# A pre-norm decoder layer on one core: float16 halves for the values and probabilities of cross-attention, a new order of steps in self-attention, and the feed-forward's first tiles inside cross-attention's last group

## The chip, the cores and the metric

The kernel is one launch on one core of a Trainium2 chip. Its five engines are TensorE (PE in the rows, with PEld for its weight loads), VectorE (DVE), ScalarE (ACT), GpSimd (POOL) and SyncE (SP), which only issues transfers here. The metric is the device time of one launch in microseconds (us); lower is better. Every engine runs its own instructions strictly in the order in which the kernel lists them, and waits where a semaphore has not reached its value.

## The reference, cut to what matters

The input x has 32 sequences of 64 tokens with 512 features: 2048 tokens, handled as 16 tiles of 128 rows. Three sub-layers follow each other, each on the layer norm of the residual.

```python
x = x + self_attention(layernorm(x))        # 32 heads of 16, 8 key/value heads, rope, causal mask
x = x + cross_attention(layernorm(x), ctx)  # 32 query heads of 128, 8 key/value heads, rope, mask by batch
x = x + ffn(layernorm(x))                   # gate and up 512 -> 1792 (int4 with group scales), silu, down

# cross-attention
q = rope(layernorm(x) @ Wq)                 # (B, 64, 32 heads, 128)
k = rope(ctx @ Wk); v = ctx @ Wv            # (B, 64, 8 heads, 128), each serves 4 query heads
attn = softmax(mask(q @ k.T / sqrt(128)))
x = (attn @ v) @ Wo
```

## The kernel before, in words

There are four stages, each a block with a barrier at its end: setup (`build`, to about 60 us of the profiled execution), self-attention together with the keys and values of cross-attention (`self_attention_and_keys_values`, to about 665), cross-attention (`cross_attention`, to about 1589), feed-forward (`feed_forward`, to the end).

Large products are float32 split into a high and a low part, three matmuls of 512 columns for each of four slices of the contraction (`split3`, L114 to L116: x_h w_h, x_h w_l, x_l w_h). One such product is 12 matmuls.

**Self-attention.** One turn works on a group of four tiles, so there are four turns. A turn is cut into 16 units, one for each block of heads; what each engine does in a unit, and in which order, is set by one list, `steps`, which a loop over the units fills. `unit(kind, lag)` puts one step in every unit, `put(kind, places)` puts the few others in the units that the tables name (`LN`, `PROJ`, `KEY`, `VALUE` and so on). All engines go through the same list and take what is theirs, so the order of the calls of `unit` and `put` is the order within a unit. A unit of TensorE is: transpose the exponentials of one block (`turn`), multiply with the values (`pv`), the scores of a later block (`score`), then one to three of the others: a transpose of a normalised tile (`lnT`), a query projection (`proj`), a key or value product of the context (`ck`, `cv`), a part of the output projection (`dense`, `y`). These others share three PSUM banks, `psQ`, in a ring: `last_reads` makes each wait until the product three uses ahead has been read by the step that `readers` names. VectorE reads most of them. The value product is read by ScalarE alone (`cv_out`, L838), which copies it as float32 for a store to `v_scratch`. The low halves of the queries after rope (`rope_lo`, L921) are four VectorE instructions in a row, for the four heads of a block, and stand near the head of the unit, ahead of `lnT_out`, `turn`, `norm`, `ck_out` and `proj_out`.

**Cross-attention.** Eight turns, one for each key/value head, of four groups of four tiles. `section` lists the steps of one group: N normalises the probabilities (GpSimd, L1369), T transposes them on TensorE (L1257) and ScalarE copies them to SBUF as float32 (`pt`, L1335), PV multiplies them with the values (L1268, float32, two row halves b of 64 partitions, two tiles t each), Y is the output projection, q, rope and S are the queries, their rope and the scores of the next group. In the last group of the last turn the steps of a next group fall away. After each Y of the last turn VectorE adds the residual (L1421) and takes the statistics of the tile for the feed-forward's norm (L1424, L1009).

**Feed-forward.** After the barrier come 1/sqrt of all 16 variances (`Rstd`), then the first weights, and 16 tiles normalised, transposed and split (`Normalise`: `ln` on VectorE, `lnT` on TensorE and ScalarE, `ln_lo` on VectorE), mixed with the first two gate and up products (`gu`, L1595 and L1596). The steady part starts after tile 15.

## Time and profile before

| | us |
|---|---|
| runs (3) | 1974.63, 1975.15, 1982.47; median 1975.15 |
| the profiled execution | 1984.56, with a span of 1982.8 |
| TensorE busy | 1796.9 (91%) |
| VectorE, ScalarE, GpSimd busy | 1173.6, 1117.9, 859.7 |
| mean granted clock of TensorE | 0.944 of full speed |

The profile gives busy time for each engine, the clock that TensorE was granted, the chain of waits, and every instruction with its start, its duration and what ended the idle time ahead of it. A duration of a matmul has the length of the pipeline in it; what a stream of matmuls costs is the distance of their starts.

### The profile page before, as it was taken

How to read it: one execution, taken by the hardware profiler on the slowest of the kernel's cores; microseconds unless marked ns; L12 is line 12 of the kernel's file. 1: busy time of each engine (PE TensorE's matmuls, PEld its weight loads, DVE VectorE, ACT ScalarE, POOL GpSimd, SP SyncE). 2: the span in 40 equal slices, each digit the busy share in tenths (PEclk: the TensorE clock that was granted, in tenths of full speed). 3: DMA queues.
4: the chain of work that ended last, by engine and by line, in shares of the span. 5: the costliest groups of instructions: out<-in, count | busy, mean ns of one | idle time of the engine just before them, and what ended most of it. 6: DMA issues, size and time to landing. Idle time of an engine off the chain costs nothing. (4 is left out here: it accounts for less than half of the span.)

```text
span 1982.8 us, 36021 instructions
## 1 busy us (share of the span) xinstructions
PE 1796.9 (91%) x12048; PEld 1335.4 (67%) x12048; DVE 1173.6 (59%) x1873; ACT 1117.9 (56%) x2844; POOL 859.7 (43%) x662
## 2 busy tenths in 40 slices
PE   4579889879898689999999999999999969999998
PEld 3367667667676467777777777777777735555555
DVE  6345555564554455545555555555456568877786
ACT  2355656556554255656556655566555456666664
POOL 0225325335234144544445444554435326666664
PEclk9679899899898899999999999999999979999999
DMA  6122212222222210201111111102010021111102
GB/s 239 41 76 91 97 59 88 92 70 77 89 75 95 87 33 22 64 11 48 37 42 42 32 42 42 42 11 63 21 42 23 0 87 42 43 42 42 42 0 86
DMA packets 101543, 113.00 MB, mean 57 GB/s; under 512 B 11969, under 2 KB 69953, under 8 KB 100801
## 3 DMA queue, kind: packets, MB, share of 16 engines
q1 hardware_dynamic: 96448, 110.18, 17.5%
q10 hardware_dynamic: 4992, 1.48, 0.3%
q8 instruction: 61, 1.00, 0.2%
q14 instruction: 42, 0.34, 0.1%
HBM read 87.52 MB, written 24.12 MB: 56 GB/s over the span
## 5 line engine op out<-in xcount | busy, mean ns | idle before, releaser
L1328 ACT ACTIVATE pr_x<-psX,mx_x 128x64 f32<-128x64 f32 x512 | 152.9, 325 | 220.3 <-DVE mx_x L1401 220.3
L1369 POOL TENSOR_TENSOR pr_x<-pr_x,rinv_x 128x512 f32<-128x512 f32 x64 | 66.9, 1046 | 401.7 <-DVE rinv_x L1407 401.7
L114 PE MATMUL psX<-xtx_h,wq_h 128*128 128x512 f32 x512 | 213.9, 418 | 3.9 <-issue 3.9
L1360 POOL TENSOR_TENSOR swx<-swx,sinx 128x512 f32<-128x512 f32 x128 | 173.6, 1357 | 93.7 <-ACT swx L1311 91.8
L114 PE MATMUL psX<-wo_h,ot_h 128*128 128x512 f32 x512 | 206.1, 403 | 0.0
L115 PE MATMUL psX<-xtx_l,wq_h 128*128 128x512 f32 x512 | 201.6, 394 | 0.0
L116 PE MATMUL psX<-xtx_h,wq_l 128*128 128x512 f32 x512 | 201.6, 394 | 0.0
L115 PE MATMUL psX<-wo_l,ot_h 128*128 128x512 f32 x512 | 200.2, 391 | 0.0
L116 PE MATMUL psX<-wo_h,ot_l 128*128 128x512 f32 x512 | 199.5, 390 | 0.0
L1363 POOL TENSOR_TENSOR t1x<-t1x,swx 128x512 f32<-128x512 f32 x128 | 179.8, 1405 | 18.7 <-POOL swx L1360 0.4
L1595 PE MATMUL psF<-xtf_h,wgu 128*128 128x512 f16 x448 | 173.6, 387 | 7.3 <-issue 2.8
L1596 PE MATMUL psF<-xtf_l,wgu 128*128 128x512 f16 x448 | 172.4, 385 | 0.0
L1421 DVE TENSOR_TENSOR x_res<-psX,x_res 128x512 f32<-128x512 f32 x128 | 88.2, 689 | 138.9 <-PE psX L116 138.8
L1386 DVE TENSOR_TENSOR t1x<-psX,cosx 128x512 f32<-128x512 f32 x128 | 88.4, 691 | 129.0 <-ACT swx L1311 128.8
L1395 DVE TENSOR_TENSOR q_l<-t1x,q_h 128x512 f16<-128x512 f32 x128 | 128.9, 1007 | 23.2 <-ACT q_h L1319 23.2
L1310 ACT ACTIVATE swx<-psX 64x512 f32<-64x512 f32 x128 | 76.2, 596 | 77.8 <-PE psX L116 76.6
L114 PEld LDWEIGHTS psX<-xtx_h,wq_h 128*128 128x128 f32 x512 | 97.3, 190 | 30.9 <-issue 14.5
L114 PEld LDWEIGHTS psX<-wo_h,ot_h 128*128 128x128 f32 x512 | 96.4, 188 | 29.1 <-issue 10.9
L1675 POOL TENSOR_TENSOR h_l<-up_a,h_h 128x512 fp32r<-128x512 f32 x56 | 71.3, 1274 | 99.2 <-ACT h_h L1651 99.2
L116 PEld LDWEIGHTS psX<-xtx_h,wq_l 128*128 128x128 f32 x512 | 96.9, 189 | 21.9
L1328 ACT ACTIVATION_READ_ACCUMULATOR pr_x<-psX,mx_x 128x1 f32 x512 | 111.3, 217 | 0.0
L1319 ACT ACTIVATE q_h<-t1x 128x512 f16<-128x512 f32 x128 | 80.6, 630 | 53.4 <-POOL t1x L1363 53.4
(203 smaller groups left out, 4991.3 us busy)
## 6 DMA issues: line engine op xcount, KB each, us to landing
w_raw<-in_wv SPq DMA_DIRECT2D x32, 256.0 KB, 3.1
w_raw<-in_wk SPq DMA_DIRECT2D x32, 256.0 KB, 2.9
v_scratch<-v_out SPq DMA_DIRECT2D x32, 256.0 KB, 2.9
k_scratch<-k_out SPq DMA_DIRECT2D x32, 256.0 KB, 2.5
stage_x<-in_wq SPq DMA_DIRECT2D x32, 256.0 KB, 2.7
k_x<-k_scratch SPq DMA_DIRECT2D x32, 256.0 KB, 3.5
v_x<-v_scratch SPq DMA_DIRECT2D x32, 256.0 KB, 3.6
stage_x<-in_wo SPq DMA_DIRECT2D x32, 256.0 KB, 2.6
```

Source lines behind the costliest of these rows:

```text
L114: nc.tensor.matmul(out, wh, xh, start=first, stop=False)
L115: nc.tensor.matmul(out, wh, xl, start=False, stop=False)
L116: return nc.tensor.matmul(out, wl, xh, start=False, stop=last)
L1319: nc.scalar.activation(dst[:, :, n, :], t1[:, (n % 2) * GT:(n % 2 + 1) * GT].rearrange("p (c q) -> p c q", q=S), ACT.Copy).then_inc(s_rh.s ...
L1328: last = nc.scalar.activation(pr[:, o:o + S], psS[n][:, c * S:(c + 1) * S], ACT.Exp, bias=mx[:, n * 8 + c:n * 8 + c + 1], accum_out=sums[: ...
L1360: nc.gpsimd.tensor_tensor(sw[:, o:o + GT], sw[:, o:o + GT], sinx[:, c:c + GT], ALU.mult).then_inc(s_t2.sem, 1)
L1363: nc.gpsimd.tensor_tensor(t1[:, o:o + GT], t1[:, o:o + GT], sw[:, o:o + GT], ALU.add).then_inc(s_r.sem, 1)
L1386: nc.vector.tensor_tensor(t1[:, o:o + GT], psQ[n % 2][:, :], cosx[:, c:c + GT], ALU.mult).then_inc(s_t1.sem, 1)
L1395: nc.vector.tensor_tensor(lo, t1[:, o:o + GT].rearrange("p (c q) -> p c q", q=S), hi, ALU.subtract).then_inc(s_rl.sem, 1)
L1421: nc.vector.tensor_tensor(xr(y), psY[n % 2][:, :], xr(y), ALU.add).then_inc(s_xr.sem, 1)
L1595: nc.tensor.matmul(bank[:, :], w[:, wc:wc + P], xt_h[:, c:c + GT], start=True, stop=False)
L1596: nc.tensor.matmul(bank[:, :], w[:, wc:wc + P], xt_l[:, c:c + GT], start=False, stop=True).then_inc(s_z.sem, 1)
```

## The change

In words: (1) in self-attention the two halves of the rope split come last in a unit, the low half is spread over two units with two heads in each, the residual's step comes ahead of the others, and the tables are moved by a unit here and there; (2) the values are stored as a high and a low float16 half instead of one float32, the high half by ScalarE as before, the low one by a new VectorE step; (3) the transposed probabilities in cross-attention become two float16 halves too, with one more VectorE step for each, and a product of probabilities and values is three float16 terms with the two row halves alternating; (4) the first PV and the second T change places around a query product; (5) the last group of the last turn has a list of its own, `tail`, with the norm of the feed-forward's tiles 0 to 11, and its first gate and up weights; the feed-forward's block starts from tile 12.

```diff
-        PROJ = (-6, -5, -3, 2, 5)
+        PROJ = (-6, -6, -2, 2, 6)
...
-        V, V_TURN = (-6,), (0,)
-        CT = (0, 1, 3, 5)
-        KEY = (6, 7, 8, 9, 12, 13, 14, 15)
-        VALUE = (5, 6, 7, 8, 11, 12, 14, 15)
+        V, V_TURN = (-5,), (0,)
+        CT = (1, 3, 4, 5)
+        KEY = (7, 8, 9, 10, 12, 13, 14, 15)
+        VALUE = (5, 6, 7, 8, 12, 13, 15, 16)
...
-            put("rope_hi", PROJ, 2)
-            put("rope_lo", PROJ, 3)
...
+            unit("y_out", 18, 4)
             put("v_turn_out", V_TURN, 1)
             put("cv_out", VALUE, 1)
             put("ck_out", KEY, 1)
             put("v_out", V, 1)
             put("proj_out", PROJ, 1)
-            unit("y_out", 18, 4)
+            put("rope_hi", PROJ, 2)
+            put("rope_lo", PROJ, 3)
+            put("rope_lo_rest", PROJ, 4)
...
             unit("dense", 16, 4)
+            unit("y", 17, 4)
...
-                if kind == "rope_lo" and n > 0:
+                if kind in ("rope_lo", "rope_lo_rest") and n > 0:
...
-                    for h in range(HPG):
+                    for h in ((0, 1) if kind == "rope_lo" else (2, 3)):
...
+                if kind == "cv_out":
+                    v.wait_ge(v_h.sem, v_h.at(i, n))
+                    nc.vector.tensor_tensor(value_half(n, 1), bank.of("cv", n)[:, :].rearrange("p (g d) -> p g d", d=HD_X),
+                                            value_half(n, 0), ALU.subtract).then_inc(v_s.sem, 1)
...
-                   ("w2", tg, 2), ("PV", tg, 0), ("rope", nxt, 0), ("w2", tg, 3), ("q", nxt, 2), ("T", tg, 1),
+                   ("w2", tg, 2), ("T", tg, 1), ("rope", nxt, 0), ("w2", tg, 3), ("q", nxt, 2), ("PV", tg, 0),
...
+        L = GROUPS - 1
+        tail = [("N", L, 1), ("f_rstd", 0, 0), ("T", L, 0), ("f_ln", 0, 0), ("f_lnT", 0, 0), ("f_ln", 0, 1), ("PV", L, 0), ("f_lnT", 0, 1),
+                ("T", L, 1), ("f_ln_lo", 0, 0), ("f_ln_lo", 0, 1), ("f_ln", 0, 2), ("f_lnT", 0, 2), ("f_ln", 0, 3), ("f_lnT", 0, 3),
+                ("f_ln_lo", 0, 2), ("PV", L, 1), ("f_ln_lo", 0, 3)]
+        for y in range(4):
+            t = 4 + 2 * y
+            tail += [("f_ln", 0, t), ("f_ln", 0, t + 1), ("Y", L, y), ("f_lnT", 0, t), ("f_lnT", 0, t + 1),
+                     ("f_ln_lo", 0, t), ("f_ln_lo", 0, t + 1), ("f_w", 0, y)]
...
-                    for b in range(2):
-                        for t in range(2):
-                            rows = slice(b * S, (b + 1) * S)
-                            vc = (tg % 2) * 512 + (2 * n + t) * HD_X
-                            last = nc.tensor.matmul(psO[b][:, t * 256:(t + 1) * 256], vt[rows, vc:vc + HD_X],
-                                                    pt[rows, n * 512 + t * 256:n * 512 + (t + 1) * 256], start=True, stop=True)
+                    for t in range(2):
+                        vc, pc = (tg % 2) * 1024 + (2 * n + t) * 256, n * 512 + t * 256
+                        for term, (a, p_) in enumerate(((0, pt_h), (0, pt_l), (1, pt_h))):
+                            for b in range(2):
+                                rows = slice(b * S, (b + 1) * S)
+                                last = nc.tensor.matmul(psO[b][:, t * 256:(t + 1) * 256], vt[rows, vc + a * HD_X:vc + (a + 1) * HD_X],
+                                                        p_[rows, pc:pc + 256], start=(term == 0), stop=(term == 2))
...
+                if kind == "T":
+                    u = 2 * tg + n
+                    sl = slice(n * 512, (n + 1) * 512)
+                    v.wait_ge(s_pt.sem, s_pt.at(i, u))
+                    nc.vector.tensor_tensor(pt_l[:, sl], psS[n][:, :], pt_h[:, sl], ALU.subtract).then_inc(s_pl.sem, 1)
...
-            for n in range(2):
-
-                for at_, (kind, t) in enumerate(tiles_through(4 + 6 * n, 10 + 6 * n)):
-                    if at_ == (3 if eng is nc.vector else 0):
+            prologue("rstd", 1)
+            prologue("ready", EARLY)
+            for n in range(2):
+                for kind in ("ln", "gu", "lnT", "ln_lo"):
+                    if kind == "gu":
                         step(-1, "gu", 2 * GROUPS, n, True)
-                    prologue(kind, t)
+                    else:
+                        for t in range(EARLY + 2 * n, EARLY + 2 * n + 2):
+                            prologue(kind, t)
```

The bytes stored to and loaded from `v_scratch` are the same: 1024 float16 in place of 512 float32 for a row of a store.

VectorE in a turn of self-attention, three units around the key products 4 to 6; qm_l is the low half of the queries, pta_l of the probabilities, t1k the key product's cosine term, v_out the value product's store buffer. Before:

```order
L985 SCALAR_TENSOR_TENSOR k_out<-t1k,k_out 128x512
L921 SCALAR_TENSOR_TENSOR qm_l<-t1a,small,qm_h 128x8x64 x4
L941 TENSOR_TENSOR pta_l<-psA,pta_h 128x512
L981 TENSOR_TENSOR t1k<-psA,csx 128x512
L908 REGISTER_ALU
L913 SCALAR_TENSOR_TENSOR t1a<-psA,small,cos_a 128x512
L915 SCALAR_TENSOR_TENSOR swa<-swa,small,sin_a 128x512
```

The same place now:

```order
L986 TENSOR_TENSOR v_out<-psA,v_out 128x4x128
L993 TENSOR_TENSOR t1k<-psA,csx 128x512
L928 SCALAR_TENSOR_TENSOR qm_l<-t1a,small,qm_h 128x8x64 x2
L937 REGISTER_ALU
L939 TENSOR_REDUCE mx_a<-psA 128x8
L997 SCALAR_TENSOR_TENSOR k_out<-t1k,k_out 128x512
L949 TENSOR_TENSOR pta_l<-psA,pta_h 128x512
L986 TENSOR_TENSOR v_out<-psA,v_out 128x4x128
L993 TENSOR_TENSOR t1k<-psA,csx 128x512
L928 SCALAR_TENSOR_TENSOR qm_l<-t1a,small,qm_h 128x8x64 x2
```

The four instructions of the low half stood ahead of pta_l and of the reading of the product. They now stand behind both, two in each unit, and the new reading of the value product stands ahead of the key product's.

ScalarE at the head of a turn's first group in cross-attention; swx is the swapped query, pt_x the copied probabilities, ot_h the high half of PV's result. Before:

```order
L1288 ACTIVATE wo_h<-stage_x 128x512
L1335 ACTIVATE pt_x<-psX 128x512
L1310 ACTIVATE swx<-psX 64x512
L1311 ACTIVATE swx<-psX 64x512
L1288 ACTIVATE wo_h<-stage_x 128x512
L1342 ACTIVATE ot_h<-psX 128x8x64 x2
L1319 ACTIVATE q_h<-t1x 128x8x64
```

And now:

```order
L1372 ACTIVATE wo_h<-stage_x 128x512
L1425 ACTIVATE pt_x_hi<-psX 128x512
L1400 ACTIVATE swx<-psX 64x512
L1401 ACTIVATE swx<-psX 64x512
L1372 ACTIVATE wo_h<-stage_x 128x512
L1425 ACTIVATE pt_x_hi<-psX 128x512
L1409 ACTIVATE q_h<-t1x 128x8x64
```

The second copy of probabilities has taken the place of the first ot_h, which comes two query products later than the first copy.

VectorE in the last group of cross-attention, from the first probabilities on; xn_f is a normalised tile of the feed-forward and xtf_l its low half. In the kernel before, the ot_l rows and four times x_res, stats, mv are all that stands here. Now:

```order
L1506 TENSOR_TENSOR pt_x_lo<-psX,pt_x_hi 128x512
L1058 TENSOR_SCALAR xn_f<-x_res,mv,rstd 128x512 x2
L1514 TENSOR_TENSOR ot_l<-psX,ot_h 128x8x64 x2
L1506 TENSOR_TENSOR pt_x_lo<-psX,pt_x_hi 128x512
L1062 TENSOR_TENSOR xtf_l<-psX,xtf_h 128x4x128 x2
L1058 TENSOR_SCALAR xn_f<-x_res,mv,rstd 128x512 x2
L1062 TENSOR_TENSOR xtf_l<-psX,xtf_h 128x4x128
L1514 TENSOR_TENSOR ot_l<-psX,ot_h 128x8x64 x2
L1062 TENSOR_TENSOR xtf_l<-psX,xtf_h 128x4x128
L1058 TENSOR_SCALAR xn_f<-x_res,mv,rstd 128x512 x2
L1520 TENSOR_TENSOR x_res<-psX,x_res 128x512
```

Four tiles' norms stand between the two ot_l, and from there on two tiles' norms stand around each x_res.

## Rows read from the trace of the kernel before

**Rows 1.** Stretches: us, busy of PE, PEld, DVE, ACT, POOL, granted clock, DMA.
```profile
138.17:282.44 144.27, 124.73 (x1215) 98.47 (x1213) 81.32 (x140) 82.46 (x187) 55.40 (x42) 0.91 0.24 78
...
735.00:1555.00 820.00, 818.71 (x5088) 642.20 (x5087) 457.81 (x670) 487.64 (x1556) 391.28 (x300) 1.00 0.12 35
...
1588.90:1628.50 39.60, 23.59 (x98) 12.93 (x99) 28.88 (x48) 22.09 (x37) 6.37 (x5) 0.73 0.34 107
```

**Rows 2.** Timeline, PE in turn 2: start, us, instruction, [idle before <-releaser].
```profile
159.59 0.65 PE L646 MATMUL psA<-ident,xna 128*128 128x128 f32 x4 [3.19 <-DVE xta_l L893]
...
214.45 0.48 PE L114 MATMUL psA<-ctx_h,wkx_h 128*128 128x512 f32 x1 [3.19 <-DVE t1k L981]
...
232.99 0.48 PE L657 MATMUL psA<-ident,v32a 128*128 128x128 f32 x1 [3.33 <-DVE t1k L981]
```

**Rows 3.** Timeline, DVE at the first of those places.
```profile
154.11 4.75 DVE L921 SCALAR_TENSOR_TENSOR qm_l<-t1a,small,qm_h 128x512 f16<-128x512 f32 x4
158.78 0.68 DVE L893 TENSOR_TENSOR xta_l<-psA,xta_h 128x512 fp32r<-128x512 f32 x1
```

**Rows 4.** Timeline, ACT and DVE in a unit with no rope.
```profile
168.28 0.59 ACT L838 ACTIVATE v_out<-psA 128x512 f32<-128x512 f32 x1
168.42 0.69 DVE L941 TENSOR_TENSOR pta_l<-psA,pta_h 128x512 f16<-128x512 f32 x1 [1.38 <-ACT pta_h L805]
...
169.33 0.49 DVE L957 TENSOR_TENSOR ona<-psA,rinv_a 128x128 f32<-128x128 f32 x2
```

**Rows 5.** Timeline, the start of self-attention.
```profile
82.66 1.16 POOL L861 TENSOR_TENSOR k_compact<-t1a,k_compact 128x512 f16<-128x512 f32 x1
...
91.87 0.58 PE L677 MATMUL psA<-causal_b,ident_b 128*128 128x512 bf16 x1 [14.12 <-issue]
```

**Rows 6.** Timeline, PE: a PV of cross-attention whole, its neighbours, its last two records.
```profile
1001.23 0.39 PE L116 MATMUL psX<-xtx_h,wq_l 128*128 128x512 f32 x1
1001.55 1.14 PE L1268 MATMUL psX<-pt_x,v_x 64*128 64x256 f32 x8
1002.62 0.50 PE L114 MATMUL psX<-wo_h,ot_h 128*128 128x512 f32 x1
...
1002.30 0.39 PE L1268 MATMUL psX<-pt_x,v_x 64*128 64x256 f32 x2
```

**Rows 7.** Timeline, PE: self-attention's pv; two float16 matmuls of the feed-forward.
```profile
206.71 0.19 PE L114 MATMUL psA<-va_h,pta_h 64*128 64x17 f16 x2
206.75 0.18 PE L115 MATMUL psA<-va_l,pta_h 64*128 64x17 f16 x2
...
1700.20 0.38 PE L1596 MATMUL psF<-xtf_l,wgu 128*128 128x512 f16 x1
1700.42 0.38 PE L1595 MATMUL psF<-xtf_h,wgu 128*128 128x512 f16 x1
```

**Rows 8.** Timeline, first group of a turn of cross-attention: second N, first PV.
```profile
828.20 1.04 POOL L1369 TENSOR_TENSOR pr_x<-pr_x,rinv_x 128x512 f32<-128x512 f32 x1 [2.72 <-DVE rinv_x L1407]
...
829.78 0.49 PE L1268 MATMUL psX<-pt_x,v_x 64*128 64x256 f32 x2 [0.18 <-ACT pt_x L1335]
```

**Rows 9.** Timeline: first Y of the last group, the next block, its steady part.
```profile
1574.33 0.79 PE L114 MATMUL psX<-wo_h,ot_h 128*128 128x512 f32 x1
...
1588.94 1.28 ACT L1020 ACT_TABLE_LOAD   x1 [13.42 <-PEq L1105]
...
1628.10 0.60 PE L1595 MATMUL psF<-xtf_h,wgu 128*128 128x512 f16 x1 [1.60 <-DVE xtf_l L1048]
```

**Rows 10.** Groups of DVE, 1564.6 to 1588.9 and 1588.9 to 1628.5: busy us, mean ns.
```profile
L1424 DVE BATCH_NORM_STATS2 stats<-x_res 128x6 f32<-128x512 f32 x5 | 3.5, 695 | 0.2
L1421 DVE TENSOR_TENSOR x_res<-psX,x_res 128x512 f32<-128x512 f32 x4 | 2.8, 692 | 5.4 <-PE psX L116 5.4
...
L1048 DVE TENSOR_TENSOR xtf_l<-psF,xtf_h 128x512 f16<-128x512 f32 x16 | 11.0, 688 | 5.5 <-ACT xtf_h L1054 5.5
L1044 DVE TENSOR_SCALAR xn_f<-x_res,mv,rstd 128x512 f32<-128x512 f32 x16 | 9.5, 607 | 0.0
```

More of the change, by code:

```diff
@@ L511, in last_reads @@
                 kind, event, ahead = uses[n]
[L512 to L513 removed]
+                return [(signal.sem, signal.at(turn + ahead, event)) for signal in readers(kind)]
         def program(eng, step, before_last=lambda: None):
@@ L641, in step @@
                 if kind in USES:
-                    pe.wait_ge(*bank.last_reads(use))
+                    for read, value in bank.last_reads(use):
+                        pe.wait_ge(read, value)
                 if kind == "lnT":
@@ L1158, in turn @@
                 for tg in range(GROUPS):
-                    for kind, g_, n in section(tg, more):
+                    for kind, g_, n in section(tg, more) if more or tg < GROUPS - 1 else tail:
                         step(i, kind, g_, n, more)
```

219 lines of the change are left out of this document (127 added, 92 removed).

## The prediction

> **What bounds the kernel now.** I first read the stretches with their busy times and granted clocks, stage by stage. From 735 to 1555 TensorE is busy 818.7 of 820 us at full clock [rows 1]: there only less TensorE work, or work that it does faster, can save time. Self-attention is another case. Its second turn takes 144.3 us, in which TensorE is busy 124.7, at a clock of 0.91, while VectorE and ScalarE are busy 81 and 82 [rows 1]. No engine is full; the order of the queues bounds it. The join of cross-attention and feed-forward, 1588.9 to 1628.5, has TensorE busy 23.6 of 39.6 us at 0.73 [rows 1].
>
> Second, the timeline of TensorE in a turn of self-attention, with the releaser of each gap. The gaps of that turn sum to about 19.5 us; the three longest are 3.19, 3.19 and 3.33 us, each until VectorE has read a bank [rows 2]. Third, VectorE's own timeline at the first of them: it was not waiting, it worked for 4.75 us on the four low halves of the queries, and only then took the 0.68 us step (xta_l) for which TensorE stood still [rows 3]. The same block stands before the other two gaps. So those gaps are a place in a queue, not a lack of throughput.
>
> **The change, part by part.** I work against the profiled execution, 1984.6 us, and move to the median at the end.
>
> *Self-attention, the gaps.* The block of 4.75 us goes behind all readings of banks and is cut in two, each some 2.4 us, at the end of a unit of about 8. The three long gaps go, 9.7 us a turn [rows 2], and about 4 us of shorter gaps with the same cause (a bank read late by VectorE, or by ScalarE behind its high half of rope). What is late next? The value product's bank is now free after a VectorE step and not after ScalarE's. In a unit without rope, transposes start at 167.16 or so, ScalarE's copy of the value product ends at 168.87, pta_l at 169.11, the normalisation at 169.82 [rows 4]. The new step costs what pta_l costs, the same kind of subtraction with PSUM in and float16 out: 0.69 us [rows 4]; so it ends at about 170.5, where TensorE wants the bank at about 169.6. That is 0.9 us, in some five units of a turn in which a product needs the bank released last, behind a normalisation; the value projection of self-attention waits 1.6 us for the last key product by the same count, and the swap for key product 7 about 0.8. New waits sum to 7 us a turn. From 19.5 I subtract 13.7 and add back: five of the old shorter waits stay in some form, so I take gaps of 10 after, a gain of 9.5 a turn. The VectorE work added, 8 times 0.69 or 5.5 us a turn, is otherwise hidden: 81 and 5.5 of 144, and of 130, is under 70%.
>
> *Self-attention, the clock.* At 0.91 of full speed, 0.09 times 144 or 13 us a turn are lost to half clock (1.2 instead of 2.4 GHz in stretches that follow gaps). Fewer gaps of 3 us return part: I take 2.5 us. Bounds: 0 and 13. So 12 us a turn, times 3 for turns 2 to 4: 36. The first turn's start: the first scores stand at 91.87 after 14 us of nothing, and wait for a chain that begins with the key projection and passes POOL's step at 82.66 [rows 5]. That projection now comes ahead of the value projection, a product of about 5 us at that clock, so the chain starts 5 us sooner. The rest of the first turn and the last part, where the same blocks stand: 4 us. Self-attention: 45 us. Its ends are 0 (each gap only moves to another bank) and 80 (gaps and half clock almost gone).
>
> *Cross-attention's products.* One PV takes from 1001.55 to 1002.62, 1.07 us, for four float32 matmuls that leave eight records [rows 6]. The last two of them start together, at 1002.30 [rows 6], and the others too in pairs, 0.21 us apart: four distances of 0.214 are 0.856, and 0.21 are the way in and out. I read the pairs as the two row halves b, each on its own 64 rows of the array. Self-attention's pv bears this out: its float16 matmuls go out as high-high, low-high, high-low for one half and then the same for the other, but the rows show two of the first kind starting at 206.71 and two of the second at 206.75 [rows 7]; two streams run beside each other. A float16 matmul of 512 columns takes 0.216 us from start to start [rows 7], so one of 256 takes 0.108. After the change each half has six: 0.65 us in place of 0.856. That is 0.21 us for each of 64 PVs, 13.5 us. Bounds, since no row has 256 float16 columns on 64 rows: 0.65 if both halves stream fully, 12 times 0.108 or 1.30 if one after the other, which adds 28 us. I take 0.65, by the rows that show pairs.
>
> The Trainium skill, page "TensorE: Matmul & The Clock Gate", section "Part 3: Packing small matmuls", puts the measured speedup of four row tiles at 3.07 and not 4. An estimate by that ratio would have two halves stream 1.53 times as fast as one, PV's core at 0.85 us, and the gain at nothing: the sum would be 13 us higher. This trace has pairs of float32 records at the distance of one record, which speaks for the full factor.
>
> *Cross-attention's waits.* Second T now follows one query product and not two. Its N must be done: in a first group of a turn, the worst, POOL ends it at 829.24 [rows 8], and TensorE would reach T at about 829.35. It just fits, and other groups have a microsecond more. The low half of the probabilities is one more VectorE step of 0.69, and it has two query products, over 5 us, to be done in; the old order had one and already waited 0.18 us in such a group [rows 8]. The second PV follows the first by one query product, 2.8 us, and needs ot_l: ScalarE's swap, its two copies, VectorE's two subtractions come out at about 0.3 us late in first groups, some 2 us in all. VectorE's 64 steps of 0.69, 44 us, lie in a stage in which it was busy 458 of 820 [rows 1]. Net 12 us (11.5).
>
> *The join.* Before: first Y at 1574.33, the barrier with ScalarE's table load at 1588.94, the steady part at 1628.10 [rows 9]. Now the table load (1.28) and the square root precede the first copy of probabilities, and four tiles' norms, three low halves and two pt_x_lo stand ahead of the second ot_l. I make the first Y 6.8 us later, 1581. From there VectorE sets the pace: per Y two norms, the residual, the statistics, two low halves, 2 x 0.61 + 0.69 + 0.70 + 0.18 + 2 x 0.69 = 4.2 us [rows 10], against 2.73 for TensorE's Y. Three of those, the last Y and what follows it end the block at 1600.3, 11.4 later. After it only tiles 12 to 15 remain: two gate and up products of about 6 us each, as now, with four transposes and the last low half, and a start-up of 1.5: 18.7 us. Steady part at 1619 against 1628.1, a gain of 9. Bounds: a gain of 16 if the norms hide between the Ys, a loss of 3 if half clock stretches all of them.
>
> **Sum.** 1984.6 - 45 - 12 - 9 = 1918.6. The profiled execution lies 9.4 us above the median of the runs; the median comes out at 1909.
>
> **Rivals.** In the median's scale.
>
> *1, the gaps only move:* the ring has three banks, and all of them are now read by VectorE. For: nearly every gap already names VectorE, and each unit's chain (transposes, ScalarE, pta_l, normalisation) stays. Against: where no rope stands in the way the banks are read in time [rows 4]. Self-attention then gains 3 us and not 45: 1951.
>
> *2, nearly all of it returns:* with no gap over 2 us TensorE also keeps its full clock. For: 19.5 and 13 us a turn is what there is. Self-attention gains 80: 1874. Against: the new waits that I count.
>
> *3, the halves don't pair* in float16 or only in part: 1.30 or 0.85 us for PV's core; 1909 + 41 = 1950, or 1922 by the ratio of 1.53 alone. Against: rows 6 and 7.
>
> *4, slower than before:* VectorE's queue bounds self-attention. Its place is the new step at the value product's bank. If each of the eight waits as long as a product behind rope does today, 3.2 us, that is 26 us a turn, 102 in all, and the time is 2011. It decides from 2.1 us for each of those products, where 8 x 2.1 x 4 eats the whole gain of 66. Against: VectorE would have to be near full, and it is at 56% of the turn [rows 1].
>
> **How the numbers follow.** The forecast 0.53 (its own range 1889 to 1929), rival 1 0.17, rival 2 0.12, rival 3 0.10, rival 4 0.06, and 0.02 that the parts cancel near no change. The range of 1875 to 1952 takes the forecast, rivals 1 and 3, and half of rival 2. Faster by over 0.5% (about 10 us, what a measurement of this kernel can tell from no change) 0.92, the same 0.02, slower 0.06.
>
> **What would show it.** Gaps: in a turn no TensorE gap over 2 us whose releaser is VectorE, and VectorE's qm_l in rows of two with about 2.4 us; a turn near 131 us. The new step near 0.69 us. Cross-attention: from PV's first record to the next product 0.86 us, and one group shorter by 0.4 us of about 27.4; over 1.2 us would show rival 3. A wait of T on POOL's pr_x would show that the transpose came too soon. Join: first Y of the last group about 17 us after the last scores instead of 10, then Ys 4.2 us apart, and the steady part about 54 us after those scores instead of 63.6. I am wrong on the main term if a turn stays above 140 us, on the sum if value products wait over 2 us each.

## The result: 1955.5 us against 1975; the direction held, the size did not

The changed kernel takes 1955.53 us (median of four runs, 1955.11 to 1956.85), the kernel before 1974.89: a ratio of 0.9895, 95% interval 0.987 to 0.992. That is 19 us less, where 66 were forecast, and 3.5 us above the range. The changed kernel's profiled execution (1955.8 us, span 1954.0) stands at its own median. That of before (1984.6) lies 9.4 us above its own, so the kernel before was profiled a second time. That execution (1974.7 us, span 1972.9) is the one to compare with.

In the tables "last stretch" runs from the 49th score product to the hand-over, the first transpose of cross-attention. "Rest" is all from the hand-over to the end of the span. Stretches 1 to 3 have sixteen units of self-attention each. All in us, from TensorE's timeline.

| kernel | first scores | stretches 1, 2, 3 | last stretch | hand-over | rest |
|---|---|---|---|---|---|
| before, first profile | 91.9 | 127.9, 142.3, 143.5 | 159.6 | 665.2 | 1317.6 |
| before, second profile | 92.1 | 123.7, 138.2, 141.7 | 159.6 | 655.3 | 1317.6 |
| changed | 87.4 | 117.3, 137.9, 138.3 | 168.5 | 649.4 | 1304.7 |

The 10 us between the two executions of before all lie in self-attention; from the hand-over on they agree to 0.1 us. So the change gained 6.0 us in self-attention (forecast 45) and 13.0 in the rest (forecast 21). Here are the same stretches as windows, first of before (second execution), then of the changed kernel; the columns are the stretch, its length, and the busy time (and instructions) of each engine, the granted clock, DMA share and rate.

```profile
core 0: us, PE busy (x) PEld busy (x) DVE busy (x) ACT busy (x) POOL busy (x), PEclk, DMA share, GB/s
215.77:354.00 138.23, 122.05 (x1218) 96.26 (x1213) 78.44 (x140) 81.09 (x185) 54.15 (x42) 0.93 0.26 83
354.00:495.70 141.70, 125.17 (x1219) 98.79 (x1213) 79.49 (x141) 83.91 (x189) 54.43 (x42) 0.89 0.25 81
```

```profile
204.66:342.58 137.92, 119.83 (x1213) 93.94 (x1213) 86.68 (x149) 81.77 (x186) 55.17 (x42) 0.95 0.26 84
342.58:480.89 138.31, 120.86 (x1219) 94.62 (x1213) 86.38 (x149) 81.77 (x186) 55.20 (x42) 0.95 0.26 83
480.89:649.35 168.46, 134.34 (x1301) 103.78 (x1301) 91.15 (x182) 83.08 (x187) 50.07 (x39) 0.92 0.24 80
```

Subtract TensorE's busy time from each length: 16.2 and 16.5 us of gaps before, 18.1 and 17.5 after. The gaps did not shrink in sum; the longest became shorter, and there are more of them. What stretches 2 and 3 gained is busy time, 122 to 125 us against 120 to 121, at a granted clock of 0.95 in place of 0.93 and 0.89.

Where the gaps went is on TensorE's timeline of the changed kernel. The gaps of 3.2 us and more of [rows 2] are gone from stretches 2 and 3, where the longest is now 2.65. Here are one of stretch 1, two of stretch 2, and a longer one in the last stretch (the bracket names what ended the wait):

```profile
175.76 0.79 PE L114 MATMUL psA<-xta_h,wv_h 128*128 128x512 f32 x1 [2.65 <-DVE t1k L993]
217.85 0.48 PE L663 MATMUL psA<-ident,v32a 128*128 128x128 f32 x1 [2.50 <-DVE v_out L986]
259.01 0.50 PE L114 MATMUL psA<-wvx_h,ctx_h 128*128 128x512 f32 x1 [2.15 <-DVE x_res L977]
581.96 0.61 PE L683 MATMUL psA<-causal_b,ident_b 128*128 128x512 bf16 x1 [3.19 <-DVE qm_l L928]
```

VectorE's timeline ahead of the second (compare [rows 3]): no rope block, but pta_l and the new v_out, one behind the other. Ahead of the last gap, half of the rope block:

```profile
215.91 0.69 DVE L997 SCALAR_TENSOR_TENSOR k_out<-t1k,k_out 128x512 f16<-128x512 f32 x1 [2.82 <-ACT k_out L840]
216.52 0.68 DVE L949 TENSOR_TENSOR pta_l<-psA,pta_h 128x512 f16<-128x512 f32 x1
217.12 0.68 DVE L986 TENSOR_TENSOR v_out<-psA,v_out 128x512 f16<-128x512 f32 x1
...
578.73 3.17 DVE L928 SCALAR_TENSOR_TENSOR qm_l<-t1a,small,qm_h 128x512 f16<-128x512 f32 x2
```

Now cross-attention. In a PV of the changed kernel (compare [rows 6]) the twelve matmuls go in pairs 0.11 us apart, and the next product comes 0.76 us behind the first of them. The last row is the second PV of a first group:

```profile
735.85 0.28 PE L1352 MATMUL psX<-pt_x_hi,v_x 64*128 64x256 f16 x2
735.97 0.27 PE L1352 MATMUL psX<-pt_x_lo,v_x 64*128 64x256 f16 x2
736.08 0.38 PE L1352 MATMUL psX<-pt_x_hi,v_x 64*128 64x256 f16 x4
...
736.61 0.50 PE L114 MATMUL psX<-xtx_h,wq_h 128*128 128x512 f32 x1
...
821.59 0.29 PE L1352 MATMUL psX<-pt_x_hi,v_x 64*128 64x256 f16 x2 [1.63 <-DVE ot_l L1514]
```

A plain group (from one first score product to the next) fell from 27.37 to 26.75 us, 0.31 per PV; but the first group of a turn rose from 27.7 to 28.5. From the hand-over to the start of the last group's first score product (1549.88 in the second profile of before, 1539.86 now) cross-attention gained 4.0 us. From there to the end it is 423.0 us against 414.1, so the join gained 8.9. Here are, for the changed kernel, the first Y, the start of the steady part (the third gate and up product, at 1628.10 in [rows 9]), a wait inside that product, and the fourth product:

```profile
1562.67 0.80 PE L114 MATMUL psX<-wo_h,ot_h 128*128 128x512 f32 x1
...
1593.95 0.39 PE L1666 MATMUL psF<-xtf_h,wgu 128*128 128x512 f16 x1 [1.87 <-DVE xtf_l L1062]
...
1600.49 0.61 PE L1666 MATMUL psF<-xtf_h,wgu 128*128 128x512 f16 x1 [3.78 <-ACT gate_a L1711]
...
1606.93 0.39 PE L1666 MATMUL psF<-xtf_h,wgu 128*128 128x512 f16 x1
```

### The profile page after: what moved, and what is told of

The parts are those of the page before. It is cut to its first block and busy times, and to the rows that moved or that the text cites. A ratio compares the mean times of both kernels' runs of the same rounds, so it can differ in the third digit from the quotient of the medians.

```text
span 1954.0 us, 36657 instructions
## 1 busy us (share of the span) xinstructions
PE 1760.7 (90%) x12304; PEld 1308.5 (67%) x12304; DVE 1240.9 (64%) x1971; ACT 1115.2 (57%) x2845; POOL 858.0 (44%) x662
## 5 line engine op out<-in xcount | busy, mean ns | idle before, releaser
L1453 POOL TENSOR_TENSOR t1x<-t1x,swx 128x512 f32<-128x512 f32 x128 | 175.3, 1369 | 19.8 <-DVE t1x L1480 1.2
L1489 DVE TENSOR_TENSOR q_l<-t1x,q_h 128x512 f16<-128x512 f32 x128 | 138.5, 1082 | 6.2 <-ACT q_h L1409 6.2
L801 ACT ACTIVATE pr_a<-psA,mx_a 128x64 f32<-128x64 f32 x256 | 55.8, 329 | 103.5 <-DVE mx_a L939 103.5
L116 PEld LDWEIGHTS psX<-wo_h,ot_l 128*128 128x128 f32 x512 | 96.6, 189 | 20.5
```

The lines of the kernel that those rows point to most:

```text
L116: return nc.tensor.matmul(out, wl, xh, start=False, stop=last)
L1453: nc.gpsimd.tensor_tensor(t1[:, o:o + GT], t1[:, o:o + GT], sw[:, o:o + GT], ALU.add).then_inc(s_r.sem, 1)
L1489: nc.vector.tensor_tensor(lo, t1[:, o:o + GT].rearrange("p (c q) -> p c q", q=S), hi, ALU.subtract).then_inc(s_rl.sem, 1)
```

## The experiments

Medians come from several series, between which the median of the kernel before moved (1975.1, 1984.6, 1980.6 and 1976.6 us), while its fastest execution stayed between 1973.4 and 1976.0. So ratios of different series can differ by up to 0.5% without a cause in the kernel, and small differences are read from the stretches of the profiles. In the five kernels that share the changed kernel's self-attention, itself among them, the stretches repeat to 0.7 us, but the first scores stand anywhere from 84.1 to 87.4; in the kernel before, stretches 1 and 2 alone differ by 4 us each between its two executions. A hand-over of one execution is therefore good to some 3 us, and worse for orders like that of before.

| kernel | median | ratio to before (95%) | hand-over | rest |
|---|---|---|---|---|
| before, again | 1975.2 | 1.0006 (0.9991 to 1.0022) | 655.3 | 1317.6 |
| order alone | 1957.9 | 0.9908 (0.9884 to 0.9931) | 638.6 | 1317.6 |
| no low half of values | 1944.6 | 0.9846 (0.9819 to 0.9874) | 637.4 | 1303.4 |
| old order | 1973.2 | 0.9975 (0.9954 to 0.9995) | 664.4 | 1307.0 |
| old section | 1958.9 | 0.9885 (0.9851 to 0.9918) | 646.9 | 1308.4 |
| wo step later | 1941.4 | 0.9788 (0.9754 to 0.9822) | 649.0 | 1289.8 |
| PV half by half | 1950.9 | 0.9836 (0.9803 to 0.9868) | 647.8 | 1308.1 |
| tail in a row | 1967.9 | 0.9916 (0.9889 to 0.9943) | 648.5 | 1317.3 |
| short rope block | 1955.7 | 0.9871 (0.9840 to 0.9903) | 642.3 | 1317.9 |
| rope first | 1966.2 | 0.9932 (0.9909 to 0.9955) | 659.8 | 1303.6 |
| rope in one piece | 1958.9 | 0.9894 (0.9863 to 0.9925) | 654.9 | 1301.2 |
| values split later | 1931.8 | 0.9757 (0.9727 to 0.9786) | 638.7 | 1290.8 |
| readings first | 1942.1 | 0.9792 (0.9735 to 0.9850) | 651.7 | 1289.6 |
| keys and values first | 1932.5 | 0.9753 (0.9698 to 0.9809) | 640.1 | 1289.6 |
| y first | 1932.4 | 0.9747 (0.9691 to 0.9802) | 638.0 | 1292.4 |

**Before, again.**

> The kernel before, unchanged, profiled a second time, since its first profiled execution lay 9.4 us above the median. One theory: the excess lies in self-attention, whose TensorE clock differs from execution to execution, and the profile now shows a span near 1973 with a second turn of about 137 to 140 us instead of 144.3; then self-attention really gained only some 7 us from the change and not the 15.9 of the two first profiles. Rival: the excess is spread over all stages or lies in the setup; then a turn stays at 142 to 144 us.

The excess lay in self-attention, as the first theory had it. A place that differs is the rope block at which the prediction counted its first long gap. In [rows 3] it took 4.75 us; here the four heads took 2.73 in all, and the gap behind it did not occur:

```profile
152.02 2.73 DVE L921 SCALAR_TENSOR_TENSOR qm_l<-t1a,small,qm_h 128x512 f16<-128x512 f32 x4
```

The traces show what stood beside it. In the first execution GpSimd started a step at 155.25; the block's two steps ahead of that time took 0.75 us each, the two behind it 1.76 and 1.75. In the second execution GpSimd started the same step at 154.75, as the block ended, and all four took 0.75. The two rows, first and second execution:

```profile
155.25 1.39 POOL L865 TENSOR_TENSOR wkx_l<-w_raw,wkx_h 128x512 fp32r<-128x512 f32 x1 [2.48 <-ACT wkx_h L817]
154.75 1.28 POOL L865 TENSOR_TENSOR wkx_l<-w_raw,wkx_h 128x512 fp32r<-128x512 f32 x1 [4.08 <-ACT wkx_h L817]
```

Of the three long gaps of [rows 2], this second turn has one of 3.19 and one of 1.08.

**Order alone, no low half, old order.** Three kernels split the edit of self-attention. The second leaves VectorE's step out, and zeros stand in the place of the low half:

```diff
-                                         ACT.Copy).then_inc(v_h.sem, 1)
+                                         ACT.Copy).then_inc(v_s.sem, 1)
...
-                if kind == "cv_out":           # VectorE
-                    v.wait_ge(v_h.sem, v_h.at(i, n))
-                    nc.vector.tensor_tensor(value_half(n, 1), ..., ALU.subtract).then_inc(v_s.sem, 1)
```

The first is the kernel before with the new tables, order of steps and two-piece block; the third is the changed kernel with those three taken back.

> The kernel before with only the order of self-attention changed (the tables of places, the rope steps last, the low half of the queries in two pieces, y before the transposes); values stay float32, everything else as before. Theory A, the new VectorE step on the value product's bank took the gain back: without it the order is worth its 36 us or so, self-attention is 25 us or more shorter than before, and the time is 1940 to 1948. Theory B, the gaps only moved to other banks whoever reads them: self-attention gains as little as in the changed kernel (7 to 16 us), 1959 to 1968, and the sum of TensorE's gaps in a turn stays at 16 to 19 us.

> The changed kernel without VectorE's low half of the values in self-attention: the bank is released by ScalarE's copy as before, and the low half that is stored is zero, so it leaves that part of the values out. Theory A: 8 steps of 0.7 us a turn and the waits that name them (4.9 us a turn) go, with clock about 5 to 6 us a turn, 1931 to 1936. Theory B: the waits at those banks turn into others within the same unit; under 2 us a turn, 1948 to 1955.

> The changed kernel with self-attention's order as before it (old tables, rope first, low half in one piece), but with the float16 values and their VectorE step. It prices the step in the old order and the order as a whole. Theory A: the step costs in the old order what it costs in the new, 5 us a turn, and the order is worth 30 us or more: 1985 or above. Theory B: the order is worth little with the step in place: 1962 to 1970. Rival C: the old order was so tuned that it is no worse, 1950 to 1957.

The order alone moves the hand-over from 655.3 to 638.6 (16.7 us); with the value step the changed kernel stands at 649.4 (10.7 back), without it at 637.4 (12 back, of which 3.6 lie ahead of the first scores, so that 8.4 are left). In the old order the step costs 9.0 (664.4 against 655.3). Within some 3 us the two add up whichever is made first: the order gives about 16, the step takes 8 to 11. None of the three times fell in a range of theory A: 1957.9 is just under B's range, 1944.6 and 1973.2 lie between A and B. A was right that the step costs, but at about 10 us and not 20; B was right that the order is worth little: 17 us and not 36. This is the second stretch with the order alone:

```profile
201.98:336.10 134.12, 118.35 (x1212) 93.30 (x1213) 82.92 (x141) 81.78 (x186) 55.20 (x42) 0.96 0.27 86
```

134.12 less 118.35 is 15.8 us of gaps, against 16.2 before, with no value step in the way. Of the 4.1 us gained, 3.7 are busy time, at a clock of 0.96 in place of 0.93.

**Old section.** The edit puts `("PV", tg, 0)` where `("T", tg, 1)` stood and the other way round.

> The changed kernel with cross-attention's old order in its groups (second T behind the third query product, first PV behind the second), the float16 halves kept. In the changed kernel the second PV of each of the eight first groups waits 1.7 to 2.9 us for ot_l, 14 us in all; in the old order this PV has two more products between it and the first. Theory A: the transposes that came sooner brought nothing and cost these waits; the first PV now waits about 0.5 us for the low half of the probabilities in first groups, no wait elsewhere, a gain of 8 to 10 us against the changed kernel: 1945 to 1948. Theory B: the low half needs the second product in between in every group; 0.5 us in 32 groups are lost and only the 14 us are won: 1957 or more.

Both missed in what they expected of the groups (B's time came out, by another way): first groups take 29.04 us instead of 28.54, plain groups stay at 26.75. The waits changed their name and not their sum. First the old section's row for the high halves in PV from 720 to 1520, then the changed kernel's:

```profile
L1352 PE MATMUL psX<-pt_x_hi,v_x 64*128 64x256 f16 x464 | 48.7, 274 | 14.9 <-DVE pt_x_lo L1506 14.9
```

```profile
L1352 PE MATMUL psX<-pt_x_hi,v_x 64*128 64x256 f16 x464 | 48.8, 274 | 13.3 <-DVE ot_l L1514 13.3
```

So the earlier transposes are worth 0.5 us in each first group, and the cause of the wait was not yet found.

**wo step later.** VectorE's timeline in a first group of the changed kernel shows it; the POOL rows are GpSimd's, from the same place:

```profile
810.75 0.69 DVE L1377 TENSOR_TENSOR wo_l<-stage_x,wo_h 128x512 fp32r<-128x512 f32 x1 [2.95 <-ACT wo_h L1372]
...
812.66 1.80 DVE L1377 TENSOR_TENSOR wo_l<-stage_x,wo_h 128x512 fp32r<-128x512 f32 x1
...
815.59 0.68 DVE L1377 TENSOR_TENSOR wo_l<-stage_x,wo_h 128x512 fp32r<-128x512 f32 x1
...
817.87 1.78 DVE L1377 TENSOR_TENSOR wo_l<-stage_x,wo_h 128x512 fp32r<-128x512 f32 x1
819.57 0.68 DVE L1480 TENSOR_TENSOR t1x<-psX,cosx 128x512 f32<-128x512 f32 x1
820.17 1.27 DVE L1514 TENSOR_TENSOR ot_l<-psX,ot_h 128x512 fp32r<-128x512 f32 x2
...
812.63 1.28 POOL L1450 TENSOR_TENSOR swx<-swx,sinx 128x512 f32<-128x512 f32 x1
...
815.58 1.81 POOL L1450 TENSOR_TENSOR swx<-swx,sinx 128x512 f32<-128x512 f32 x1
```

The same subtraction takes 0.69 us at 810.75, where GpSimd is idle, and 1.80 beside GpSimd's swx at 812.63. At 815.59 it is the other way round: it takes 0.68, and GpSimd's swx 1.81 in place of 1.28. The last of the four pieces, 1.78 us, stands just ahead of the ot_l that TensorE waits for. The new version moves it, and has the first Y wait for each quarter of wo only where it reads it:

```diff
-                   ("w2", tg, 2), ("T", tg, 1), ("rope", nxt, 0), ("w2", tg, 3), ("q", nxt, 2), ("PV", tg, 0),
+                   ("w2", tg, 2), ("T", tg, 1), ("rope", nxt, 0), ("q", nxt, 2), ("PV", tg, 0), ("w2", tg, 3),
...
-                    if y == 0:
-                        pe.wait_ge(w_lo.sem, w_lo.at(i, 7))
...
                     for h in range(HPG):
+                        if y == 0:
+                            pe.wait_ge(w_lo.sem, w_lo.at(i, 4 + h))
```

> The changed kernel with one step of cross-attention moved: the split of the last quarter of wo (w2, 3) stands behind the first PV and not ahead of the third query product, and the first Y waits for each quarter of wo only where it reads it. VectorE's piece of this step took 1.8 us right ahead of the low half of ot for which the second PV waits. Theory A: that step is the cause; the wait falls from 1.7 to 0.2 us or less in eight groups, 1942 to 1945. Theory B: the wait comes from the whole queue (four such steps and two low halves), and moves to the first Y: 1950 to 1955.

Theory A. First groups fall to 27.1 us, the rest from the hand-over on to 1289.8. VectorE and TensorE at the same place:

```profile
816.04 0.69 DVE L1480 TENSOR_TENSOR t1x<-psX,cosx 128x512 f32<-128x512 f32 x1
816.65 1.28 DVE L1514 TENSOR_TENSOR ot_l<-psX,ot_h 128x512 fp32r<-128x512 f32 x2
...
818.07 0.28 PE L1352 MATMUL psX<-pt_x_hi,v_x 64*128 64x256 f16 x2 [0.22 <-DVE ot_l L1514]
```

**PV half by half.** The loop over b stands outside the loop over the three terms.

> The changed kernel with PV's twelve matmuls of a pair of tiles written as six for one half of the rows and then six for the other (three and three per tile), in place of taking turns. Theory A: each half of the rows has a stream of its own and runs ahead of the program's order, as the pairs of self-attention's pv in the profile of before suggest; PV stays at 0.76 us and the time at 1955. Theory B: TensorE starts them in the order of the program, so only neighbours overlap; PV takes 1.1 to 1.3 us, 64 times 0.35 to 0.55 more: 1978 to 1990.

Theory A. Three products on the same 64 rows are now neighbours in the program, and yet the records pair as before, and plain groups take 26.77 us. The two kernels do not differ in this. The rest is 3.4 us longer in the profiled execution, the slowest of its four (1957.7 us), because two first groups took 32.5 and 30.4 us, where the changed kernel has one of 31.1 (below).

```profile
737.85 0.29 PE L1352 MATMUL psX<-pt_x_hi,v_x 64*128 64x256 f16 x2
737.97 0.28 PE L1352 MATMUL psX<-pt_x_lo,v_x 64*128 64x256 f16 x2
738.08 0.39 PE L1352 MATMUL psX<-pt_x_hi,v_x 64*128 64x256 f16 x4
```

**Tail in a row.** Behind the square root come the last group's T, PV and four Ys as they stood, and only then feed-forward's norms and transposes.

> The changed kernel with feed-forward's first tiles behind the four Ys of the last group instead of among them (the square root and its table load stay ahead of the first transpose). Theory A: the gain of 9 us at the join comes from the interleaving; the Ys return to 2.7 us and start 5 us sooner, but eight to twelve tiles at 1.5 to 2 us each then stand alone: 6 to 10 us more, 1961 to 1966. Theory B: what was gained is the barrier and the weights loaded ahead, and the interleaving is worth nothing: 1953 to 1957.

Theory A, and more than it: the rest is 12.6 us longer than in the changed kernel, as long as before the change, although cross-attention keeps its gain. From the last group's scores to the end it takes 427.8 us, against 414.1 in the changed kernel and 423.0 before. TensorE then waits for one pair of tiles after another, this row and three like it:

```profile
1576.38 0.47 PE L1078 MATMUL psX<-ident,xn_f 128*128 128x128 f32 x1 [1.87 <-DVE xn_f L1058]
```

So the gain at the join is the interleaving, and loading weights ahead without it gives nothing.

**Short rope block.** In the kernel before, `for h in range(HPG)` becomes `for h in range(1)` in the step rope_lo, which leaves the low half of three heads out.

> The kernel before with VectorE's block of four low halves of the queries cut to one head (about 1.2 us in place of 4.75, four times a turn), its place unchanged; the low half of the other three heads is zero, so that part of the scores is left out. It puts the prediction's premise to the test, that this block makes the long gaps. Theory A (the prediction's): the gaps behind the block go whole, the second turn falls from 138 to 130 us or less, self-attention by 25 us or more, 1950 or less against 1975. Theory B (formed from the first experiments): a bank is asked for again three products later, and in each unit the last product asks before VectorE's reading in the next unit; taking the block away only shifts which product waits. The sum of TensorE's gaps in a turn stays at 13 to 16 us, self-attention falls by 8 to 17 us.

Nearer to theory B, though the time comes out between the two. VectorE has 10 us a turn less to do (68.7 busy against 78.4), and the gaps go from 16.2 and 16.5 to 13.5 and 11.5:

```profile
210.80:346.64 135.84, 122.29 (x1219) 96.38 (x1213) 68.73 (x128) 82.62 (x187) 53.51 (x43) 0.92 0.27 85
346.64:480.17 133.53, 121.99 (x1218) 96.28 (x1213) 68.70 (x128) 82.47 (x187) 53.45 (x43) 0.92 0.26 86
```

The hand-over moves 13 us in the profiled execution. That one took 1962.0 us and is the slowest of its four, 6.4 us above their median; the median lies some 20 us under 1975.2, and 25 under the median of before in its own series. So taking three quarters of the blamed block away altogether gives 13 to 25 us, 0.3 to 0.55 of the 45 that moving it was to give. The long gaps did go (2.22 us at most in these stretches), but two thirds and more of their sum stayed. And the clock did not rise: 0.92 in both.

**Rope first, rope in one piece.** The first puts rope_hi, rope_lo and rope_lo_rest back behind krope; the second drops rope_lo_rest, does four heads at once, and sets the last entry of PROJ to 5.

> The changed kernel with the rope steps of self-attention put back to the head of the unit (still in two pieces, tables and the rest as changed). Theory A: their place behind the readings of banks is what gained, so a turn is 4 us or more longer, as before the change, self-attention 12 us or more. Theory B: the tables gained (which products share a unit), and the place is worth under 1 us a turn: within 4 us of the changed kernel. Its last turn should in both be no shorter than 167 us.

> The changed kernel with the low half of the queries in one piece again, which lets the last query projection of a group stand one unit sooner (place 5 in place of 6). In the changed kernel's last turn scores wait 3.2 us for qm_l and a product of probabilities another 2.9 us, and the last stretch is 168.5 us against 159.6 before. Theory A: the projection's place is the cause; the two waits go and with them the half clock behind them, 6 to 8 us of the last stretch, and the other turns stay within 2 us: self-attention 5 us or more shorter. Theory B: the last stretch is longer because products of keys and values moved into it; it stays at 166 or above, and the unsplit block costs 1 us a turn in the others.

The place of the rope steps is worth 10.4 us of the hand-over, so most of the order's 16. That is near theory A: with the rope first, stretches 1 to 3 are 5.5, 3.1 and 6.5 us longer, the last one 3.4 shorter (165.1, where both theories had 167 or more). Here the gaps do differ, 19.9 and 20.2 us in stretches 2 and 3 against 18.1 and 17.5: with the value step in the way, the moved block is worth 2 to 3 us of gaps a turn, the rest of the difference is busy time. In one piece with the projection sooner, the last stretch falls from 168.5 to 164.6, where theory A had 6 to 8 us, and its wait for qm_l goes; but stretches 1 to 3 grow by 2.9, 4.5 and 3.4, and the hand-over is 5.5 later. So the sum of theory A did not hold. Each kernel loses one wait and gets another; first a row of rope first, then one of rope in one piece:

```profile
255.28 0.77 PE L114 MATMUL psA<-wd_h,cta_h 128*128 128x512 f32 x1 [3.36 <-DVE cta_l L972]
```

```profile
580.13 0.80 PE L114 MATMUL psA<-ctx_h,wkx_h 128*128 128x512 f32 x1 [3.70 <-DVE v_out L984]
```

**Values split later.** This kernel has the moved wo step too. Self-attention stores the values in float32 as before the change, and cross-attention splits them once a group, behind its last rope step:

```diff
-                   ("w1", tg, 3), ("S", nxt, 0), ("Y", tg, 3), ("S", nxt, 1), ("N", nxt, 0)]
+                   ("w1", tg, 3), ("V", nxt, 0), ("S", nxt, 0), ("Y", tg, 3), ("S", nxt, 1), ("N", nxt, 0)]
...
+                if kind == "V":                # ScalarE
...
+                    nc.scalar.activation(v_half(tg, 0), v_raw, ACT.Copy).then_inc(v_hi.sem, 1)
...
+                if kind == "V":                # GpSimd
...
+                    nc.gpsimd.tensor_tensor(v_half(tg, 1), v_raw, v_half(tg, 0), ALU.subtract).then_inc(v_lo.sem, 1)
```

> The changed kernel with the moved wo step (as in the run before) and with the values kept float32 through self-attention (ScalarE releases the bank, no VectorE step) and split in cross-attention when a group's values are loaded: high half by ScalarE (about 0.6 us), low half by GpSimd (about 1.3 us), once a group, behind the last query product, where GpSimd stood idle for 10 us. Theory A: self-attention gains the 10 us that the step cost there, and the split lies beside TensorE's work in cross-attention: self-attention's hand-over at 637 to 639, groups of 26.76 us, 10 us less than the run with the moved wo step alone. Rival: ScalarE's and GpSimd's steps delay the exponentials or the normalisation, 0.5 us or more in each of 32 groups, and the gain is lost.

Theory A: hand-over at 638.7, and the rest only 1.0 us longer than with the moved wo step alone. GpSimd's step takes 1.45 us, in time in which it had stood idle:

```profile
L1456 POOL TENSOR_TENSOR v_x<-v_x_raw,v_x 128x512 f16<-128x512 f32 x30 | 43.6, 1454 | 52.5 <-ACT v_x L1390 52.5
```

At 1931.8 us this version, which leaves nothing out, beats both kernels: its ratio to before ends at 0.9786, where that of the changed kernel begins at 0.987.

**Readings first.** What holds a turn at 134 us then? Three kernels move readings of the three banks ahead of the unit's transposed probabilities, all of them or some. The first:

```diff
+            unit("y_out", 18, 4)
+            put("v_turn_out", V_TURN, 1)
+            put("cv_out", VALUE, 1)
+            put("ck_out", KEY, 1)
+            put("v_out", V, 1)
+            put("proj_out", PROJ, 1)
             unit("turn", 1)
```

> The version with float32 values and the moved wo step (1931.8 us), with all readings of the ring's banks (y, v, keys, values, projections) placed ahead of the unit's transposed probabilities on VectorE and ScalarE; rope stays last. In a unit with three products, the third asks for the bank of the first of the unit before, and VectorE reads that bank only behind pta_l of the present unit, which waits for this unit's transposes. Theory A: it is this place in the unit that holds a turn at 134 us; with the readings first TensorE's gaps that name v_out, t1k, t1a and x_res fall from about 10 us a turn to under 4 and self-attention by 15 us or more: 1917 or less. Theory B: the gaps only move once more, now to pta_l and the scores, since the softmax chain then stands behind readings: self-attention within 6 us of 638.7, 1926 to 1938. Theory C: the softmax chain is the bound and gets longer with every step put ahead of it: 1945 or more.

> The same, with only the readings of key and value products ahead of the transposed probabilities. Theory A: half of the gain above, a turn of 130 to 132 us, 1922 to 1926. Theory B: within 3 us of 1931.8. Theory C: above 1936.

> The same, with only the residual of y (x_res, for which the first value product of a turn waits 2.15 us, once a turn, and other products 1.1 and 0.6) ahead of the transposed probabilities. Theory A: those three waits go, 3 us a turn and 1920 to 1924. Theory B: they move, within 3 us of 1931.8.

The first came out between B and C: the hand-over is 13 us later, though the gaps of the second and third stretch, 16.4 us each, sum to the same as in the version that it starts from (15.4 and 17.1). What grew there is busy time, at a clock of 0.94 and 0.92 in place of 0.96. As B said, waits of t1k stay and others now name pta_l, the step that was passed:

```profile
312.73 0.79 PE L114 MATMUL psA<-xta_h,wv_h 128*128 128x512 f32 x1 [2.07 <-DVE t1k L984]
318.98 0.30 PE L695 MATMUL psA<-ident,pr_a 128*128 128x128 f32 x1 [1.66 <-DVE pta_l L944]
```

The other two are B: both within 1 us of 1931.8. So what holds a turn at 134 us stays open: no run here brought it below 133.5.

## Why the prediction was right and wrong

**Self-attention, the main term (forecast 45, measured 6).** Three steps of it failed, and one sum in it does not close: 19.5 less 13.7 plus the 7 of new waits is 12.8 us of gaps left in a turn, and the prediction takes 10 without saying why. By 12.8 the gain in gaps is 6.7 a turn and not 9.5, and the term 37 us in place of 45.

First, "9.7 us a turn" came from one turn of one execution. The second turn of the first profile has three gaps of 3.2 us; the repeat has one, and the block in front of the first took 2.73 us and not 4.75, since GpSimd's step did not fall beside it. The move from the profiled execution to the median took its 9.4 us off the sum, but the gaps to be gained were counted in the very stage where the excess lay.

Second, and larger: that a gap whose cause is moved is gained. In stretches 2 and 3 TensorE's gaps summed to 16 us each in the second execution of before (16.5 and 19.4 in the first), to 16 and 17 with the order alone, 18 and 17.5 with the value step, 20 each when the rope steps then went first again, 16 with the readings first, and 13.5 and 11.5 with the block nearly gone. That was rival 1, and it had 0.17. A likely reason is that a named wait is only the last to arrive: behind it stands the next, since a product asks for its bank three products later and nearly every bank is read by the same in-order VectorE, between pta_l, the norms and rope. The runs show that waits change their name (t1k, v_out, x_res, pta_l, cta_l) while the sum moves far less than by the gap that went; no run isolates the ring of three banks as the cause.

What the order did gain, 4 to 6 us in each of stretches 2 and 3, is mostly TensorE's clock, for which the forecast allowed 2.5 a turn. Why these orders keep it higher is not shown. Shorter gaps alone don't do it: with the order alone the longest gap is 2.6 us and the clock 0.96, but the short rope block, with 2.22 at most, stays at 0.92.

Third, the last turn. The forecast gave "the rest of the first turn and the last part" 4 us. The first scores came 4.7 us sooner (forecast 5) and stretch 1 gained 6.4, but the last stretch grew by 8.9. The last query projection, one unit later by the new table, with its low half one more, is waited for; rope in one piece, which puts that back, returned 3.9 of the 8.9, and the other 5 were not traced.

**The value step (forecast 7 us of waits a turn).** It measured 8 to 11 us over the stage, under half of 28. The mechanism was right, there are waits that name the new step, but it was over-sized; rival 4, by which it made the kernel slower, did not come near.

**Cross-attention (forecast 12, measured 4).** PV gained 0.31 us and not 0.21, some 20 us over 64, since the way in and out of the pairs shrank too: rival 3 fell, and the pairs of [rows 6, 7] stood for the full factor. The failed step is "0.3 us late in first groups, some 2 us in all": it was 1.6 to 2.9, 15 us in all. The forecast counted ScalarE's and VectorE's steps on ot and left out the wo_l ahead of them in those groups; with the last of these moved, the wait at such a PV fell from 1.63 to 0.22 us. The two errors have opposite signs, and the second is the larger.

In the Trainium skill, "GPSIMD Engine Reference", section "8. Key points", it stands that GpSimd shares its SBUF interfaces with VectorE and contends with VectorE's instructions that have two SBUF inputs. The rows agree: wo_l, which reads two tiles of SBUF, took 1.8 us beside GpSimd and 0.69 alone, or kept its 0.68 while GpSimd's step grew from 1.28 to 1.81; and t1x, with one input from PSUM, took 0.68 beside a GpSimd step.

**The join (forecast 9, measured 8.9).** The interleaving carries it, as the tail in a row shows, but the size is right in part by luck. The first Y came 18 us behind the end of the last scores (forecast 17) and the Ys 3.64 us apart (4.2). The steady part then began 49 us behind those scores, where 54 were forecast and 63.6 stood before: 14 us sooner and not 9. Its first product lost 5 of them again: it waited 3.78 us for ScalarE's reading of gate_a, a wait that the forecast did not have. The product behind it starts 9.1 us sooner than before, measured from the same scores (1606.93, against 1635.90 in the first profile of before).

## What to carry to other kernels

Where products go round a few banks that one in-order engine reads, the gaps of one turn are not a budget: before forecasting, run the kernel with the blamed work taken away altogether, and forecast from what the sum of gaps then does. Count the stages' gains in two executions of before when its profile lies above the median, for the excess may sit just where the gain is looked for. Here a step added to such a ring was better done where the data is read again and an engine idled. And in a group that differs from the others (here the first of each turn) list all that stands in the queue ahead of the step that is waited for.

## What the runs showed of the hardware

- Matmuls on different 64-row halves ran beside each other in both orders tried: three neighbours on one half and then three on the other gave the same pairs 0.11 us apart as halves by turns, and the same 0.76 us for twelve of 256 columns. So for such matmuls "strictly in the order in which the kernel lists them" is to be taken for each half by itself.
- In each of the eight profiled executions with the float16 halves and the wo step in its old place, one to three first groups of a turn take 29.5 to 32.5 us in place of 28.5, at changing places. In the changed kernel it is this one. Its wait is longer than the 1.7 us of others, the record behind the wait has 0.40 us where others have 0.28, and the granted clock is 0.62 from 1258 to 1262, while it is 1.00 throughout the other first groups of 28.5 us and more. Why it is this group is not shown.

```profile
1257.95 0.40 PE L1352 MATMUL psX<-pt_x_hi,v_x 64*128 64x256 f16 x2 [2.89 <-DVE ot_l L1514]
```

- A block of four equal VectorE steps took 2.73 us in one execution and 4.75 in another of the same kernel. Each of its steps reads two tiles of SBUF, and the two long ones (1.76 and 1.75 us in place of 0.75) are those beside a GpSimd step, as for wo_l.
